# Head of the FFN on eight cores: the last token tile's normalization on VectorE, sums of y by halves, another order of the first groups, and a last store from ScalarE's queue

**Trace summary.** One profiled execution on the slowest core, in us unless ns is written; L12 is line 12 of the kernel. 1 busy time (PEld: TensorE's weight loads), 2 busy tenths in 40 slices (PEclk: granted clock), 3 DMA queues, 4 the chain that ended last, 5 costly groups with the idle time before them and its releaser, 6 DMA issues.

```text
span 391.4 us, 5648 instructions; the slowest of 8 cores (390.4 to 391.4 us)
## 1 busy us (share of the span) xinstructions
PE 383.6 (98%) x2070; PEld 314.0 (80%) x2070; DVE 279.4 (71%) x390; ACT 236.6 (60%) x407; POOL 111.1 (28%) x125
## 2 busy tenths in 40 slices
PE   8999999999999999999999999999999999999994
PEld 7888888888888888888888888888887868878543
DVE  3547994769889876789875669986856585666654
ACT  5579588787778688767668637354311666566300
POOL 1078922304414303054001000000795219400011
PEclk9999999999999999999999999999999999999998
DMA  7999622701766416033171751440000000000001
GB/s 194 300 260 322 214 90 76 261 5 54 216 163 212 162 69 201 2 107 123 40 224 44 186 192 55 161 161 2 0 0 2 2 1 3 2 0 2 2 38 70
DMA packets 12411, 41.25 MB, mean 105 GB/s; under 512 B 1376, under 2 KB 1632, under 8 KB 12256
## 3 DMA queue, kind: packets, MB, share of 16 engines
q1 hardware_dynamic: 12384, 40.90, 33.2%
HBM read 39.85 MB, written 1.05 MB: 104 GB/s over the span
## 4 chain that ended last, share of the span: by engine, by line
PE 93%; DVE 2%; issue 1%; ACT 1%; DMA 1%; POOL 0%; POOLq 0%; SPq 0%
PE work L514 45%; PE state L514 24%; PE state L796 9%; PE work L766 4%; PE work L534 3%; PE state L534 3%; PE work L796 2%; DMA raw_vk<-w_vk 1%; PE state L759 1%; PE work L732 1%; DVE stats L1600 1%; DVE y L1597 1%; PE work L575 0%; POOL rstd L1717 0%; DVE y L1612 0%
## 5 line engine op out<-in xcount | busy, mean ns | idle before, releaser
L514 PE MATMUL state<-kv_parts 128*128 128x512 f32 x336 | 83.1, 391 | 0.0
L514 PEld LDWEIGHTS state<-kv_parts 128*128 128x128 f32 x336 | 62.4, 188 | 12.6
L1262 DVE TENSOR_TENSOR kv_parts<-t,kv_parts 128x512 fp32r<-128x512 f32 x56 | 44.8, 804 | 22.5 <-ACT kv_parts L979 17.4
L972 ACT ACTIVATE t<-t,rest 128x512 f32<-128x512 f32 x33 | 23.8, 720 | 22.4 <-DVE t L1321 22.4
L514 PE MATMUL work<-w_t,x_odd 128*128 128x512 f32 x144 | 35.6, 389 | 0.0
L1637 POOL TENSOR_SCALAR ssq<-ssq 128x2 f32<-128x2 f32 (+1 forms) x13 | 6.9, 528 | 100.7 <-ACT rows L997 86.6
L514 PE MATMUL work<-w_kv,x_even 128*128 128x512 f32 x138 | 33.5, 390 | 0.0
L514 PEld LDWEIGHTS work<-w_t,x_odd 128*128 128x128 f32 x144 | 27.0, 188 | 5.6
L514 PEld LDWEIGHTS work<-w_kv,x_even 128*128 128x128 f32 x138 | 25.8, 188 | 5.3
L514 PE MATMUL work<-w_t,x_even 128*128 128x512 f32 x120 | 29.6, 389 | 0.0
L979 ACT ACTIVATE kv_parts<-t 128x512 fp32r<-128x512 f32 x44 | 27.7, 630 | 1.1
(11 more groups left out here) (195 smaller groups left out, 797.1 us busy)
## 6 DMA issues: line engine op xcount, KB each, us to landing
rows<-x_rows SPq DMA_DIRECT2D x14, 512.0 KB, 6.7
x_raw<-x_pairs SPq DMA_DIRECT2D x12, 512.0 KB, 7.5
stage_r<-w_ffn SPq DMA_DIRECT2D x10, 512.0 KB, 7.7
stage_e<-w_ffn SPq DMA_DIRECT2D x8, 512.0 KB, 5.8
stage_s<-w_ffn SPq DMA_DIRECT2D x8, 512.0 KB, 6.1
late<-w_late SPq DMA_DIRECT2D x6, 512.0 KB, 6.0
stage_c<-w_ffn SPq DMA_DIRECT2D x6, 512.0 KB, 4.2
raw_vk<-w_vk SPq DMA_DIRECT2D x8, 256.0 KB, 7.1
```

What stands on the lines that cost most here:

```text
L514: mm = pe.matmul(dst, lhs(a), rhs(b), start=start and n == 0, stop=stop and n == 2, skip_group_check=True)
L972: act.activation(slot32(use), src, ACT.Silu, scale=rest[:, use[1]:use[1] + 1]).then_inc(quarter_silu, 1)
L1262: dve.tensor_tensor(parts_of(use, 1), slot32(use)[:, 0:cols], parts_of(use, 0).bitcast(F32), ALU.subtract).then_inc(lo_ready, 1)
```

**Old kernel.**

| | value |
|---|---|
| time, median of 3 runs | 393.64 us (393.56 to 393.9) |
| the profiled execution's own time | 393.11 us |
| its span, slowest core | 391.4 us (cores 390.4 to 391.4) |
| TensorE busy | 383.6 us, 98% |
| VectorE busy | 279.4 us, 71% |
| ScalarE busy | 236.6 us, 60% |
| GpSimd busy | 111.1 us, 28% |
| chain that ended last | TensorE 93%, VectorE 2%, issue 1%, ScalarE 1%, DMA 1% |
| granted TensorE clock, mean by core | 0.996 to 1.000 |

**Computes.**

```python
# x: (1, 4096, 512); attention weights 512 x 512; FFN weights 2048 x 512 and 512 x 2048; all float32
xn = rms_norm(x)
q, k, v = silu(xn @ Wq.T), silu(xn @ Wk.T), silu(xn @ Wv.T)
g = sigmoid(xn @ Wg.T)
o = causal_linear_attention(q, k, v) * g        # a running state kv, 512 x 512, no softmax
y = layernorm(x + o @ Wp.T)                     # first layer norm

wu, wg, wd = ternary(W_up), ternary(W_gate), ternary(W_down)   # codes -1, 0, 1 times one scale each
hidden = silu(y @ wu.T) * (y @ wg.T)            # 2048 wide
out = layernorm(y + hidden @ wd.T)              # second layer norm
```

**Patch.** The last token tile leaves the common path: VectorE itself adds epsilon and writes the normalized tile, with GpSimd only for the power. The copy of y's columns and the sums are made for half of the tokens at a time. TensorE, ScalarE and VectorE get another order in the first groups. The last 128 columns are stored by ScalarE's own DMA queue.

```diff
@@ sync engine
-        for done, half in zip(((out_ready, TT), (last_half_ready, 1)), LAST_PARTS):
-            sp.wait_ge(*done)
-            sp.dma_start(out[TT - 1][:, half], y32[:, TT - 1, half]).then_inc(out_stored, 16)
-        sp.wait_ge(out_stored, 16 * (TT + 1))
+        sp.wait_ge(out_ready, TT)
+        sp.dma_start(out[TT - 1][:, LAST_PARTS[0]], y32[:, TT - 1, LAST_PARTS[0]]).then_inc(out_stored, 16)
+        sp.wait_ge(out_stored, 16 * TT)
+        sp.wait_ge(last_stored, 16)
@@ tensor
         def transpose_y(tt):
-            pe.wait_ge(y_ready, tt + 1)
+            pe.wait_ge(*((last_y_ready, 1) if tt == TT - 1 else (y_ready, tt + 1)))
...
         ffn_first(0)
-        contract_whole(0)
         ffn_second(0)
         ffn_first(1)
+        contract_whole(0)
+        ffn_third(0)
         contract_whole(1)
-        ffn_third(0)
@@ scalar
         def high_y_t(n):
-            act.wait_ge(y_combined, 3 + n)
+            act.wait_ge(y_combined, 7 + n)
...
-        for tt in range(TT):
+        for tt in range(TT - 1):
             norm_y(tt)
             high_y(tt)
-            if tt == TT - 1:
-                copy_y(2)
-            elif tt:
+            if tt:
                 copy_y(tt - 1)
+        copy_y(TT - 2)
+        high_y(TT - 1)
         copy_y(TT - 1)
...
         silu_whole(0)
+        high_y_t(0)
         silu_whole(1)
-        high_whole(0)
...
         ffn_keep(0, "P1")
-        high_y_t(0)
+        high_whole(0)
+        high_y_t(1)
         high_whole(1)
-        high_y_t(1)
...
         act.activation(last, last, ACT.Copy, scale=rstd2[:, TT - 1:TT]).then_inc(last_half_ready, 1)
+        act.wait_ge(last_half_ready, 1)
+        act.dma_start(out[TT - 1][:, LAST_PARTS[1]], last).then_inc(last_stored, 16)
@@ vector
-        for tt in range(3):
+        last = TT - 1
+        for tt in range(last):
             add_residual(tt)
         low_y(0)
-        add_residual(3)
+        add_residual(last)
+        dve.wait_ge(mean_ready, TT)
+        dve.tensor_scalar(ln[:, last, 1:2], ln[:, last, 1:2], LN_EPS, None, ALU.add).then_inc(last_var_ready, 1)
         low_y(1)
+        dve.wait_ge(rstd_ready, TT)
+        dve.tensor_scalar(y32[:, last, :], u32[:, last, :], ln[:, last, 0:1], rstd[:, last:TT], ALU.subtract,
+                          ALU.mult).then_inc(last_y_ready, 1)
         low_y(2)
-        low_y(3)
-
-        def combine_y(n):
-            dve.wait_ge(y_copied, TT)
...
+        def combine_y(half, first):
+            cols = slice(half * P, (half + 1) * P)
+            (b11, b12), (b21, b22) = ([y_columns[:, 2 * n:2 * n + 2, t * HALF + cols.start:t * HALF + cols.stop] for t in range(2)]
+                                      for n in range(2))
+            t1, t2, t3, t4 = (y_t_raw[:, n, :, cols] for n in range(4))
+            if first:
+                dve.wait_ge(y_copied, TT - 1 + half)
+                dve.wait_ge(oglo_ready, KT)
                 dve.tensor_tensor(t1, b12, b11, ALU.subtract).then_inc(y_combined, 1)
                 dve.tensor_tensor(t3, b22, b12, ALU.subtract).then_inc(y_combined, 1)
-            elif n == 1:
-                dve.wait_ge(y_combined, 1)
+            else:
+                dve.wait_ge(y_combined, 4 * half + 1)
                 dve.tensor_tensor(t2, b22, t1, ALU.subtract).then_inc(y_combined, 1)
-            else:
-                dve.wait_ge(y_combined, 3)
+                dve.wait_ge(y_combined, 4 * half + 3)
                 dve.tensor_tensor(t4, b21, t2, ALU.subtract).then_inc(y_combined, 1)
+
+        combine_y(0, True)
+        low_y(last)
+        combine_y(0, False)
+        combine_y(1, True)
+        combine_y(1, False)
...
-        combine_y(0)
         dve.wait_ge(scales_ready, 3)
         hidden_whole(0)
-        combine_y(1)
+        low_y_t(0)
         low_whole(0)
         hidden_whole(1)
-        low_y_t(0)
-        combine_y(2)
+        low_y_t(1)
         low_whole(1)
-        low_y_t(1)
@@ gpsimd
-        for tt in range(TT):
+        for tt in range(TT - 1):
             pool.wait_ge(mean_ready, tt + 1)
...
+        pool.wait_ge(last_var_ready, 1)
+        pool.tensor_tensor(rstd[:, TT - 1:TT], ln[:, TT - 1, 1:2], minus_half[:, 0:1], ALU.pow).then_inc(rstd_ready, 1)
```

More of the change, by code:

```diff
@@ L378, in build @@
     o_done, gated, oghi_ready, oglo_ready = (sem(n) for n in ("o_done", "gated", "oghi_ready", "oglo_ready"))
-    wp_done, u_ready, stats_ready, mean_ready, var_ready, rstd_ready, shift_ready, y_ready = (
-        sem(n) for n in ("wp_done", "u_ready", "stats_ready", "mean_ready", "var_ready", "rstd_ready", "shift_ready", "y_ready"))
+    wp_done, u_ready, stats_ready, mean_ready, var_ready, rstd_ready, shift_ready, y_ready, last_var_ready, last_y_ready = (
+        sem(n) for n in ("wp_done", "u_ready", "stats_ready", "mean_ready", "var_ready", "rstd_ready", "shift_ready", "y_ready", "last_var_ready", "last_y_ready"))
     yT_done, yThi_ready, yTlo_ready = sem("yT_done"), sem("yThi_ready"), sem("yTlo_ready")
@@ L392, in build @@
     out_ready, last_half_ready, out_stored = sem("out_ready"), sem("last_half_ready"), sem("out_stored")
+    last_stored = sem("last_stored")
     def wait_bank_read(engine, use):
```

**After the run.** Change in run time: -0.36%.

Over 20 runs of each kernel the median is 392.1 us against 393.77 us before. In some executions of either kernel, and in all of the run that lets ScalarE store a third tile, some cores were granted a clock of 0.93 or less and the kernel took 412 us or more; the medians hold these, the ratios leave them out, and of that run only the stores are read. The ratio is 0.9964, with a 95% interval of 0.995 to 0.9978: 1.4 us less. Forecast were 392.4 us, 1.2 us less.

What follows compares the result with a forecast made beforehand. The prediction took TensorE to bound the kernel from 303 us to the end. From 393.64 us it took 0.9 us at the head and 0.3 us at the tail, giving 392.4 us, range 391.7 to 393.5.

Steps and rivals of the forecast that it cites:

- TensorE bounds the stretch: From 303 us to the end TensorE waits only twice, 0.5 and 0.7 us; time saved there should arrive at the end.
- The last tile's y on VectorE: Ahead of the last transposes: VectorE writes the last token tile near 308.3 us, so TensorE's wait of 0.5 us goes.
- Two products put ahead of the first hidden tile's contraction: Products not needing the hidden tile come before its contraction, so TensorE's 0.7 us wait for its low part goes.
- 0.3 us come back at P6 and P7: First product with a block sum, moved forward, waits 0.2 us for its sums; a later product is 0.1 us late.
- The head's sum: Both TensorE waits removed, less the late block sums: 0.5 + 0.7 - 0.3 = 0.9 us less.
- The last 128 columns from ScalarE's queue: At the tail, two stores issued side by side: the second leaves 0.4 us sooner, counted as 0.3 us for shared engines.
- The strongest way to the other side: Block sums' chain through ScalarE and VectorE comes 1.5 us later, ScalarE's store no sooner: 394.0 us; slower by over 0.2%: 0.07.

**Why the prediction was right on the time, and wrong in two of its terms.**

The main cause of the measured 1.4 us is that TensorE, which sets the end in this stretch, no longer waits for two chains of the other engines. From the first transpose of y to the end of TensorE's work it took 83.41 us before and 82.00 us after, on each of eight cores within 0.01 us. With the head's change alone, and the stores of the kernel before, the kernel took 391.87 us against 393.26 us.

- **TensorE bounds the stretch, and what it saves at the head arrives at the end.** Right. After the change its table of waits is empty from 300 us on, and the 1.41 us stand undiminished some 65 us later. That TensorE never waits in between is not quite so: near 365 us a product starts some 0.2 us late (1.06 us after the one ahead before, 1.07 us after the change, where 0.87 us is the distance without a wait), and the table of waits doesn't hold it. It is the same in both kernels and takes nothing from the gain.
- **The last tile's y on VectorE: TensorE's wait for it goes, 0.5 us.** Right in mechanism. VectorE finished that tile at 308.36 us (308.3 was forecast), 1.3 us before TensorE took it. Too small in size: with this part alone changed, TensorE's stretch was 82.67 us, 0.74 us less.
- **Two products put ahead of the first hidden tile's contraction: the wait of 0.7 us for that tile's low part goes, and 0.3 us come back at P6 and P7, whose block sums are late.** Right in mechanism, though it is three products, P2, P6 and the next pair's P1. What came back was 0.21 us at P6 and nothing at P7. With only the sums by halves and the new order, the stretch was 82.70 us, 0.71 us less, where 0.7 - 0.3 = 0.4 us was the forecast.
- **The head's sum, 0.9 us.** Failed in size: 1.41 us. The step that failed first is taking each gain to be the idle time in the table of waits. That idle time runs from the modelled end of the last matmul to the next start, and the modelled end lies past the point where a next group would have started. From start to start, the product ahead of the contraction held TensorE for 1.74 us, where the same product holds it for 0.87 us with no wait behind it. So that wait was worth 0.87 us, and not 0.70; the one ahead of the transposes was worth 0.69 us, and not 0.53. With the 0.06 us by which P6 had been late before, and 0.21 us given back, the sum is 0.69 + 0.87 + 0.06 - 0.21 = 1.41 us. Of the 0.51 us that the forecast lacked, 0.36 us are the two waits, 0.09 us the block sums, which were less late than forecast, and 0.06 us P6, late already before. The Trainium skill, in "Perfetto Trace Analysis", section "Tensor Engine Instruction (MATMUL, LD_WEIGHTS)", says that the end of a matmul in a trace is no observation but an estimate from the instruction's size and an SBUF delay. The trace agrees: rows of 1.04 us start 0.87 us apart.
- **The last 128 columns from ScalarE's queue, 0.3 us less at the tail.** Failed: nothing was gained. The store did leave 0.4 us sooner, but landed 2.2 to 2.6 us after its issue, where it had taken 1.7 to 2.1 us. With that move alone the kernel took 393.51 us against 393.26 us, ratio 1.001 (0.9997 to 1.0023): no gain, and a loss that the times can't tell from none. The prediction named the shared transfer engines, but priced them at 0.1 of the 0.4 us. They took all of it: the last packet of the two stores ended 1.74 to 1.80 us after the first issue, and 1.72 to 1.78 us before the change, as the engines are full of the large store's packets when the small one's arrive. The Trainium skill, in "DMA: Bandwidth & Descriptors", section "Issuing engines are not separate DMA queues", says that issuing from several engines at once "will only save the time on the sequencer it takes to initiate the DMA". The traces agree that it is no more than that, and show that here even that time bought nothing.
- **The strongest way to the other side: the sums' chain 1.5 us later than laid out.** It didn't happen. The low part of the sums was ready at 316.00 us, and TensorE stood for 0.21 us.

The forecast of 1.2 us less lies close to the measured 1.4 us by luck, as two errors offset each other: the head was 0.5 us too small, and the tail 0.3 us too good.

**What to carry to other kernels.**

Price a wait of TensorE by the distance between the starts of the groups around it, less the distance that the same group has where nothing is waited for; the idle time in the table of waits was short by 0.16 and 0.17 us here, and held nothing of a wait of 0.21 us. Where TensorE is bound for a long way behind, put the products whose operands are ready ahead of the one that waits, and lay out the other engines' lists for the new first consumer: two such repairs added up almost exactly (0.74 + 0.71 against 1.41 us). Don't split the last stores over two queues for the issue time alone; look at whether the first store's packets are still going when the second's would begin.

**What the runs showed of the hardware that had not been expected.**

Two stores of 192 and 64 KB that start within 0.02 us of each other, from two queues, each take longer than two that one queue issues 0.4 us apart: 2.0 to 2.4 us and 2.2 to 2.6 us, against 1.9 to 2.1 us and 1.7 to 2.2 us, over the cores of all traces. Counted from the first issue they end at the same time: the last packet after 1.74 to 1.80 us with two queues and 1.72 to 1.78 us with one, the last landing after 2.2 to 2.6 us and 2.1 to 2.5 us. A store of 256 KB that went alone took 2.0 to 2.1 us from SyncE's queue and 2.0 to 2.2 us from ScalarE's.

In single executions one core was some 2.2 us late, which moves the kernel's time by more than the whole change did (393.66 us, where the median was 391.87 us). In the profile of the kernel with the head's change alone, which is that execution, core 6 had a span of 391.9 us and the others 389.2 to 389.7 us. Its lateness was there long before this stretch, at the first projection. Core 6's rows there:

```profile
1.11 4.21 PE L668 MATMUL state<-ones 128*128 128x128 f32 x18 [1.11 <-DVE ones L1359]
5.91 5.11 PE L534 MATMUL work<-w_kv,x_early 128*128 128x512 f32 x12 [0.59 <-ACT w_kv L909]
10.86 2.89 PE L534 MATMUL state<-w_kv,x_early 128*128 128x512 f32 x12
```

Core 5's rows in the same execution:

```profile
1.11 3.81 PE L668 MATMUL state<-ones 128*128 128x128 f32 x18 [1.11 <-DVE ones L1359]
5.67 2.97 PE L534 MATMUL work<-w_kv,x_early 128*128 128x512 f32 x12 [0.74 <-ACT w_kv L909]
8.47 2.88 PE L534 MATMUL state<-w_kv,x_early 128*128 128x512 f32 x12
```

The first twelve matmuls of that projection took 5.11 us on one core and 2.97 us on the other, with a granted clock of 1.00 on both in that stretch. On every other core of the seven traces they took 2.96 to 3.90 us. Why was not tried. It is a reason to compare stretches within a core, as above, where a change is worth less than 2 us.
